# Products that nothing reads, given to TensorE during the first two sorts of a sparsemax transformer block

### Which function is being tuned?

```python
q, k, v = jnp.split(x @ w_attn + b_attn, 3, axis=-1)       # 16 heads of 8
att = jnp.einsum('bhqd,bhkd->bhqk', q, k) * (1.0 / math.sqrt(hd))
att = sparsemax_lastdim(jnp.where(causal[None, None], att, -jnp.inf))
# sparsemax: sort a row, running sums, threshold tau; max(z - tau, 0)
y = jnp.einsum('bhqk,bhkd->bhqd', att, v)
x = _layernorm(x + (y_as_rows @ w_proj + b_proj))
scores = softmax(x @ router_w); top 2 by scores + expert_bias
x = _layernorm(x + shared_swiglu(x) + sum of the two experts, weighted by scores)
```

### What was edited?

A new piece, `fill`, multiplies a 128x128 bf16 identity by 512 columns of a bf16 table into the PSUM tile `y_ps`, a given number of times. Nobody reads what it writes, it waits for nothing and signals nothing. For batches 0 and 1 there are 64 such products in PE's order ahead of `count_short` (for batch 0 behind its last scores, for batch 1 behind `project_y` of batch 0), and 10 more directly behind `count_short`. Steps 2 to 6 keep the old order.

```diff
-    scores:0*52 sort:0 load_stacks:1
+    scores:0*52 fill:0 sort:0 load_stacks:1
...
-STEPS = (STEP, STEP, STEP, STEP, STEP, STEP, STEP)
+FILL = (64, 10)
+SHORT = STEP.replace("count_short", "count_short fill")
+STEPS = (SHORT + " fill:1", SHORT) + (STEP,) * 5
...
+                fill=[(n,) for n in FILL], project_qk=[(0,), (1,)], mask=blocks, times_v=blocks,
...
+            def fill(b, times):
+
+                for _ in range(times):
+                    nc.tensor.matmul(y_ps[:], ident16[:], mask_q[:, 0:T], start=True, stop=True)
```

More of the change, by code:

```diff
@@ L64 @@
                     residual=-1, scale_x1=-1, turn_x1=-1, logits=-1, route=-1, softmax=-1, turn_gates=-1,
-                    project_x=2, project_qk=2, project_v=2, second_parts=2, load_stacks=2)
+                    project_x=2, project_qk=2, project_v=2, second_parts=2, load_stacks=2, fill=0)
 HEAD = """
@@ L118, in schedule @@
                 down=[(j,) for j in range(TILES)], route=[(step,) for step in range(ROUTE)],
-                project_qk=[(0,), (1,)], mask=blocks, times_v=blocks,
+                fill=[(n,) for n in FILL], project_qk=[(0,), (1,)], mask=blocks, times_v=blocks,
                 transposed=[(n,) + tile for n, tile in enumerate(tiles)])
@@ L739, in _ @@
             each(pe, dict(project_x=project_x, project_qk=project_qk, project_v=project_v, scores=scores,
-                          count_short=count_short, fix=fix, turn_tau=turn_tau, transposed=transposed,
+                          fill=fill, count_short=count_short, fix=fix, turn_tau=turn_tau, transposed=transposed,
                           times_v=times_v, project_y=project_y, turn_x1=turn_x1, logits=logits,
```

### What does the profiler show before the change?

One profiled execution on the slowest core, in us unless ns is written; L12 is line 12 of the kernel. 1 busy time (PEld: TensorE's weight loads), 2 busy tenths in 40 slices (PEclk: granted clock), 3 DMA queues, 4 the chain that ended last, 5 costly groups with the idle time before them and its releaser, 6 DMA issues. The chain is left out here.

```text
span 805.3 us, 12777 instructions
## 1 busy us (share of the span) xinstructions
PE 602.6 (75%) x3776; PEld 353.8 (44%) x3781; DVE 622.2 (77%) x2537; ACT 370.0 (46%) x817; POOL 402.6 (50%) x555
## 2 busy tenths in 40 slices
PE   3473089539965998699869986998659975798785
PEld 1221034215434643464446435653446333555573
DVE  7399787996997799988997899699949997203332
ACT  3200036305742586258624862486316642675543
POOL 4110023421567555974597457845746257644333
PEclk9955559955999899999999998999979997899988
DMA  6230000120051013301230115001500020020120
GB/s 176 98 109 0 0 4 28 47 75 1 28 184 39 4 42 115 108 5 40 94 129 5 41 51 172 4 28 33 192 1 4 27 106 0 18 105 1 37 95 13
DMA packets 41626, 45.51 MB, mean 57 GB/s; under 512 B 4560, under 2 KB 39504, under 8 KB 39504
## 3 DMA queue, kind: packets, MB, share of 16 engines
q1 hardware_dynamic: 41552, 44.65, 16.9%
HBM read 23.14 MB, written 2.23 MB: 32 GB/s over the span
## 5 line engine op out<-in xcount | busy, mean ns | idle before, releaser
L881 DVE MAX8 top<-s_ps 128x8 f32<-128x64 f32 (+4 forms) x1920 | 311.9, 236 | 55.0 <-PE s_ps L608 52.8
L796 ACT ACTIVATE p_t<-t_ps 128x512 f32<-128x512 f32 x307 | 173.5, 598 | 73.0 <-PE t_ps L659 68.4
L606 PE MATMUL s_ps<-k_st,q_st 72*128 72x128 bf16 (+3 forms) x512 | 157.6, 338 | 32.4 <-DVE top L881 16.4
L517 POOL TENSOR_SCALAR_AFFINE_SELECT p_t<-p_t 128x512 f32<-128x512 f32 x128 | 95.4, 766 | 116.6 <-ACT p_t L796 116.6
L560 POOL TENSOR_TENSOR hid<-hid,gate 128x256 f32<-128x256 f32 x128 | 110.7, 865 | 46.3 <-DVE hid L1063 38.7
L546 POOL TENSOR_TENSOR hid<-silu,lin 128x256 f32<-128x256 f32 x108 | 100.7, 934 | 56.6 <-ACT lin L825 55.0
L659 PE MATMUL t_ps<-q_st,k_st 75*128 75x512 bf16 (+2 forms) x491 | 117.6, 317 | 10.8 <-ACT p_t L796 4.5
L608 PE MATMUL s_ps<-mask_q,ident 128*128 128x128 bf16 x512 | 118.3, 241 | 0.0
L672 PE MATMUL y_ps<-p_t,v_pad 128*32 128x512 f32 (+3 forms) x1024 | 93.2, 460 | 13.6 <-POOL p_t L517 13.6
L606 PEld LDWEIGHTS s_ps<-k_st,q_st 72*128 72x128 bf16 x512 | 52.7, 103 | 103.1 <-DVE top L881 69.8
L729 PE MATMUL t_ps<-hid,wd 128*128 128x256 f32 x180 | 61.9, 426 | 37.1 <-POOL hid L560 34.0
(11 more groups left out here) (146 smaller groups left out, 1018.4 us busy)
## 6 DMA issues: line engine op xcount, KB each, us to landing
gate<-gates_t SPq DMA_DIRECT2D x16, 1024.0 KB, 5.7
q_st<-parts SPq DMA_DIRECT2D x72, 128.0 KB
k_st<-parts SPq DMA_DIRECT2D x72, 128.0 KB
x_in<-in_L_attn_x SPq DMA_DIRECT2D x8, 256.0 KB, 3.1
x_res<-in_L_attn_x SPq DMA_DIRECT2D x8, 256.0 KB, 3.3
out<-f_summed SPq DMA_DIRECT2D x8, 256.0 KB, 2.2
wu<-in_L_ffn_w SPq DMA_DIRECT2D x1, 512.0 KB, 5.7
wv<-in_L_ffn_w SPq DMA_DIRECT2D x1, 512.0 KB, 6.6
```

The costliest lines, as they stand in the source:

```text
L517: last = nc.gpsimd.affine_select(out=on_diagonal, in_=on_diagonal, compare_op=ALU.is_ge, fill=0.0, base=0, pattern=[[0, 4], [1, P]], chann ...
L606: nc.tensor.matmul(bank[:, 0:w], q_st[p][0:KROWS, h * T + qt * P:h * T + qt * P + P], k_st[p][0:KROWS, h * T:h * T + w], start=True, stop= ...
L796: nc.scalar.activation(dst, src, ACT.Relu).then_inc(p_ready, 1)
L881: last = nc.vector.max(top[:, r, k, :], s_ps[(b.n * ROWSETS + r) % SBANKS][:, k:w:count])
```

### How fast was the old version?

| | |
|---|---|
| median of 3 runs | 808.68 us |
| the profiled execution | 807.25 us, span 805.3 us |
| busy: PE, DVE, ScalarE, GpSimd | 602.6, 622.2, 370.0, 402.6 us |
| mean granted clock of PE | 0.89 |

### Did it help?

The edit cost 0.62% of the run time.

The kernel became slower: 811.71 us (median of 13 runs, 807.24 to 813.43) against 806.04 us for the kernel before, timed beside it in 13 runs. The ratio over all runs is 1.0062, with a 95% interval of 1.0041 to 1.0083, so about 5 us (806.04 x 0.0062; the two medians alone would give 1.0070). The profiled execution took 813.15 us, with a span of 811.2 us.

A forecast was written before the change was run, and what follows sets the result against it. The prediction took DVE as the limit where the products are added, with only its later waits for score tiles, at most 10 us, to win. It summed +2 us in batch 0 and -3 us in batch 1 to 807.5 us, range 799 to 814.

The forecast's parts named there:

- another way: First 64 products stay at half clock, end 4 us after the sort; ten cost 4 us more: 816 us; slower 0.18.
- DVE's later waits for score tiles: Where `transposed` joins the scores, batches 0 and 1: waits of 4.8 and 5.3 us, at most 10 us to win.
- The cost in batch 0: Behind batch 0's count: ten products at half clock, ahead of the next scores tile, put DVE back by about 2 us.
- The cost in batch 1: Batch 1: 64 products start at full clock, end near 169.5 us without delaying the count; ten cost a few tenths.
- The gain of 3 us in batch 1: Batch 1, scores with `transposed`: -3 us, as the dense part may start at full clock or regain it sooner.
- The stretch between the count and the transposed products: Batches 0 and 1: 9 to 16 us of scores alone at DVE's pace, in which the clock was expected to fall.

### Why was the prediction wrong?

The change gives PE, in batches 0 and 1, 64 products that nobody reads ahead of the count of short rows (which follows the sort) and ten more right behind it. The forecast was a loss of 2 us in batch 0 and a gain of 3 us in batch 1, about 1 us less in all: 807.5 us (808.68 + 2 - 3 is 807.7). The time came out about 5 us above the kernel before. A slower kernel had been held possible by another way, with the first 64 products at half clock until 4 us behind the sort; in the trace their clock rose, and PE was through with them some 7 us before the count could run.

**The main cause: the ten products behind the count.** They stand in PE's order ahead of the scores tile that DVE wants next. With the ten alone the kernel took 1.0040 (1.0025 to 1.0055) times the kernel before, with the 64 alone 0.9997 (0.9978 to 1.0017), and with the ten cut from 512 to 128 columns each 0.9989 (0.9970 to 1.0009). In batch 0 of the changed kernel's trace they hold PE (TensorE) for 4.3 us, and DVE (VectorE) waits 3.4 us for the tile.

**What bounds the kernel there.** The prediction said that DVE is the limit while it sorts, that the products shorten no wait of the sort, and that the only gain to be had is DVE's later waits for score tiles, about 10 us in all. The first two held: from the first step of the first sort to its end DVE takes 21.8 us with and without the products. The later waits are the gain that was hoped for, and in sum they did not shrink: 5.2 and 4.8 us after the change, 4.8 and 5.3 before.

**The cost in batch 0.** It said that the clock rises under the 64, falls again in the gap ahead of the count, and that the ten then take 4.3 us at half clock and set DVE back by about 2 us. The trace shows each of these, and from the end of the sort to the negated thresholds batch 0 took 11.56 us in place of 9.51, so 2.05 us more. Only part of the 3.4 us wait is lost, since before the change DVE waited 1.5 us later on for the mending's first product, which in the changed kernel was ready.

**The cost in batch 1 was mis-sized.** It said that PE would come to the 64 at full clock and end them at 169.5 us without delaying the count, so that only the ten set DVE back, by a few tenths. In the trace of the change PE came to them at about 162 us, with the clock already at half since about 159 us (PE was 0.95 us busy from 156 to 158 us; with similar work there the kernel with the shortened ten kept its clock). The 64 ended about 1.4 us behind the point at which the count could have run (its product started at 177.77 us, the last of what it waits for on DVE ended at 176.26), the ten followed, and DVE waited 0.5 us for the count and 1.1 us for the tile: 1.6 us. This is not the same in every execution. With the 64 alone and with the ten cut to 128 columns, PE came to the 64 at full clock, and batch 1 lost nothing; with the ten alone PE met them at half clock, and batch 1 lost 1.7 us.

**The gain of 3 us in batch 1 is the step that failed.** It rested on the hope that the dense part, where scores and transposed products share PE, might begin at full clock. The same text had the reason against it: in a stretch of scores alone, at DVE's pace, the clock falls. It fell at about 104 us in batch 0 and at 186 us in batch 1, before the transposed products began (115.3 and 189.7 us), and was at half until about 128.3 and 203.3 us. So the first 13.0 and 13.6 us of the dense part ran at half clock, and 12.1 and 14.6 us in the kernel before. (The stretch between the count and the transposed products was put at 9 to 16 us; in the kernel before it is 17.2 and 11.8 us.) From the thresholds of batch 1 to the first output sum the change took 103.5 us, the kernel before 104.5: 1.0 us less where a gain of 3 was forecast. Even that cannot be put down to the clock, as the kernel with the ten cut to 128 columns took 102.8 us for the same stretch with its clock at half from 176 to about 200 us. Batch 0 had no gain (68.1 us from its thresholds to the end of the next sort, 67.7 before).

The sum by the traces is then 2.05 + 1.6 for the ten and the late 64, about 0.4 more in between, less the 1.0: 3.0 us from the start of the first sort to the first output sum. That stretch took 208.2 us before, 211.2 with the change and 211.3 with the ten alone, but 207.6 with the 64 alone and 206.4 with the ten cut to 128 columns. The measured 5 us carries an interval of about 1.7 us to either side. What lies between 3 and 5 was not resolved: the start of the first sort moves by up to 3.4 us between traces of kernels that are equal up to there, the part behind the first output sum, which no kernel here changes, took 521.5 to 526.2 us, and the kernel before had medians of 806.04, 807.88 and 808.38 us in its three sets of runs.

**Would a clock that holds have paid?** In batch 0, yes. With one more product of that kind behind each of the 14 scores tiles between the thresholds and the first transposed product, the clock was at full from about 110.3 us on, DVE's waits fell from 5.2 to 1.6 us, and the stretch to the next sort's end from 68.1 to 64.6 us (67.7 before the change). The Trainium skill's page "TensorE: Matmul & The Clock Gate", in the section "Loop structure matters more than you think", says that it is the loop nest that determines whether matmuls stay warm. Batch 0 of this trace agrees, as the products between the tiles had the clock at full from 112 to 126 us and the burst ahead of them had not. In batch 1 the held clock fell at about 189 us, just where it was needed, and DVE's waits stayed at 4.5 us (4.8 with the change). The whole kernel took 1.0018 (0.9983 to 1.0053) times the kernel before, so by its time it is not shown to be faster; it still had the ten in front of the tile, and a held clock without them was not run.

### What carries over to other kernels?

Work that is only there to raise a clock has to reach at least to the stretch that needs the clock: up to there was enough in batch 0 and not in batch 1, and a burst that ended 10 to 15 us ahead of it, with thin work between, was lost here. It must also not stand in an in-order engine's queue ahead of something that the limiting engine waits for: here ten products of 0.43 us, placed one tile too early, cost more than all the clock gave back. Before adding such work, list what the limiting engine asks of this queue next, and give the work no more time than that engine is busy elsewhere (1.5 us of flags here).

### What was not expected of the hardware?

- The clock fell without PE standing idle for long: at 186 us in the changed kernel, after 4 us in which PE was 2.51 us busy with scores at full clock. In the kernel before it did so at 44 us, PE 2.28 us busy in the 4 us ahead of it. In both stretches no single wait of PE was longer than 0.45 us.
- Nor does full busyness at half clock bring it back at once. In the kernel that holds the clock, PE was busy 8.00 of 8.00 us from 190 to 198 us at a granted clock of 0.50, and rose only after that; in the kernel with the ten alone it rose at 97.6 us, half a microsecond after the ten of batch 0, and at 176.1 us, while those of batch 1 still ran.
- When the clock falls or rises differs between executions of like code: PE came to the 64 products of batch 1 at half clock in two traces (the change, and with the held clock) and at full clock in two others (the 64 alone, and the ten cut to 128 columns). In the first two DVE then waited 0.48 us for the count, in the others not at all.
- A higher mean clock is not a shorter time. Of 25 runs of the kernel before, beside the 64 alone, 7 had a mean granted clock of 0.934 to 0.943 and a median of 809.08 us, and the other 18 had 0.881 to 0.892 and a median of 807.22 us. Where in the kernel the clock was higher is not known, as these runs left no trace.
